# Vision tower: the down projection with channels as the fixed operand, and work moved from VectorE to ScalarE

## The edit

- `DN`: 128 (or 64 + 64) channels of `Wd` are now the fixed operand and 394 tokens stream past. Channels 0 to 127 take three matmuls into bank 0. The other 64 take two into bank 1: [high, rest] of the weights in the two halves of the columns against the high part of hidden, and [rest, high] of the weights (`wd[192:320]`) against the rest of hidden; the two halves are added when they are turned back.
- The banks then hold channels on partitions. ScalarE copies both to SBUF (`down_out`, in two slots of `hid`), and a new step `DT` for each image turns them back on TensorE: for each token group a transpose of 128 channels and an f32 matmul with `both_halves` (two stacked identities, which adds the two halves). VectorE adds `h` from there.
- The second step of the layer norms is done by ScalarE as x * rstd + (-mean * rstd); GpSimd makes that bias with two small operations. The copy of the values goes to ScalarE.
- Some scratch tiles are shared, and the list of steps is another one.

```diff
-                for q in range(4):
-                    a, t = divmod(q, 2)
-                    dst = bank_d[a][0:TR, t * C:(t + 1) * C]
-                    high, low = (hid[0:n, u % HID_SLOTS, x, column(q):column(q) + TR] for x in range(2))
-                    mm(dst, high, wd_high[0:n, m, :], start=u == 0 and t == 0, stop=False)
-                    mm(dst, high, wd_low[0:n, m, :], start=False, stop=False)
-                    last = mm(dst, low, wd_high[0:n, m, :], start=False, stop=u == UNITS - 1 and t == 1)
-                last.then_inc(pair_sem["DN"], 1)
+                high, low = (hid[0:n, u % HID_SLOTS, x, 0:FT] for x in range(2))
+                first, last_unit = u == 0, u == UNITS - 1
+                mm(bank_d[0][:, 0:FT], wd_high[0:n, m, 0:128], high, start=first, stop=False)
+                mm(bank_d[0][:, 0:FT], wd_low[0:n, m, :], high, start=False, stop=False)
+                mm(bank_d[1][:, 0:FT], wd[0:n, m, 128:256], high, start=first, stop=False)
+                mm(bank_d[0][:, 0:FT], wd_high[0:n, m, 0:128], low, start=False, stop=last_unit)
+                mm(bank_d[1][:, 0:FT], wd[0:n, m, 192:320], low, start=False, stop=last_unit
+                   ).then_inc(pair_sem["DN"], 1)
+
+            def turn_down(j, a, k):
+                step = ("DT", a, 0)
+                pe.wait_ge(pair_sem["down"], nth("down", j, 1))
...
+                for t in range(2):
+                    n, lo = LIVE[t], column(2 * a + t)
+                    nc.tensor.transpose(ring_bank(step)[0:n, t * C:t * C + 128], turned_down[0][:, lo:lo + n], ident32)
+                    last = mm(ring_bank(step)[0:n, t * C + 128:(t + 1) * C], turned_down[1][:, lo:lo + n], both_halves[:, :],
+                              start=True, stop=True)
+                last.then_inc(sem["DT"][a], 1)
...
+            def down_out(j, u, k):
+                if u < UNITS - 1:
+                    return
+                act.wait_ge(pair_sem["DN"], nth("DN", j, u))
+                for b in range(2):
+                    nc.scalar.activation(turned_down[b][:, 0:FT], bank_d[b][:, 0:FT], ACT.Copy
+                                         ).then_inc(pair_sem["down"], 1)
...
-                for t in range(2):
-                    nc.vector.tensor_scalar(xn[name][a][:, t, :], src[a][:, t, :], bna[name][a][:, t, 0:1], rs2[name][a][:, t:t + 1],
-                                            ALU.subtract, ALU.mult).then_inc(sem[name][a], 1)
...
+                for t in range(2):
+                    nc.scalar.activation(xn[name][a][:, t, :], src[:, t, :], ACT.Identity, scale=rs2[name][a][:, t:t + 1],
+                                         bias=work[name][a][:, t:t + 1]).then_inc(sem[name][a], 1)
```

More of the change, by code:

```diff
@@ L63 @@
 PE_STAGES = dict(EM=1, MEAN=1, VAR=1, XT=2, Q=3, K=3, V=1, S1=6, MT=1, S2=6, PV=3, OT=2,
-                 XT2=1, KV=2, LQ=1, KVT=1, GW=1, Y=1, XT3=1)
-MADE = dict(variance=2, ln2_rstd=RSQRT_STEPS, ln3_rstd=RSQRT_STEPS, tokens=2, neg_mean=3, rstd=RSQRT_STEPS, normed=1, x_high=1,
+                 XT2=1, KV=2, LQ=1, KVT=1, GW=1, Y=1, XT3=1, DT=1)
+MADE = dict(variance=2, ln2_rstd=RSQRT_STEPS + 2, ln3_rstd=RSQRT_STEPS + 2, tokens=2, neg_mean=3, rstd=RSQRT_STEPS, normed=1, x_high=1,
             x_low=1, x_turned=2, q_high=3, q_made=3, k_high=3, k_made=3,
@@ L70 @@
             patch_high=1, patch_low=1, h2=1, ln3=6,
-            ln3_high=1, ln3_low=2, x3_turned=1)
+            ln3_high=1, ln3_low=2, x3_turned=1, result=1)
 PAIR = dict(RT=1, CT=1, router=ROUTER_STEPS, router_exp=1, gates_turned=1, gate_rows=1, gate_lows=1, G=14, U=14, DN=14,
-            tanh=14, gated=14, upped=14, hidden=14, hidden_high=14, hidden_low=14, result=2, stored=1)
+            tanh=14, gated=14, upped=14, hidden=14, hidden_high=14, hidden_low=14, down=2, stored=1)
 READ_BY = dict(EM="tokens", MEAN="neg_mean", VAR="variance", XT="x_turned", Q="q_made", K="k_made",
@@ L78 @@
                XT2="x2_turned", KV="kv", LQ="gelu_q", KVT="gelu_kv", GW="kv_proj", Y="h2",
-               XT3="x3_turned", RT="router", CT="gates_turned")
+               XT3="x3_turned", DT="result", RT="router", CT="gates_turned")
 DOUBLE = ("S1", "S2")
@@ L98 @@
 ORDER_OF_STEPS = """
[L99 to L109, removed]
+    b.OT/1 CB/0 a.Q/0 a.Q/1 a.Q/2 SPLIT/0 CB/1 b.LN2S CB/2 DN/13 SPLIT/1 U/2 CB/3 b.EM b.EM_END a.XS
+    a.DT a.K/0 CB/4 a.K/1 G/3 CB/5 a.K/2 CB/6 b.MEAN b.LN2A DN/0 a.KV/1 SPLIT/2 U/3 b.VAR a.V G/4 CB/7
+    a.LQ a.S1/0 b.DT SPLIT/3 U/4 a.S1/1 a.KVT b.XT2 G/5 SPLIT/4 CB/8 a.S1/2 U/5 b.KV/0 a.KVM b.KV/1 b.N1
+    a.S1/3 G/6 b.LQ a.S1/4 U/6 b.XT SPLIT/5 b.XT/1 DN/1 G/7 a.S1/5 a.GW b.Q/0 U/7 SPLIT/6 b.Q/1 b.Q/2
+    DN/2 DN/3 b.K/0 b.K/1 b.KVT G/8 a.MT b.K/2 b.KVM b.V U/8 b.S1/0 DN/4 b.XS SPLIT/7 b.S1/1 CB/9 G/9
+    b.GW a.Y a.S2/0 U/9 DN/5 DN/6 SPLIT/8 a.LN3S CB/10 a.S2/1 a.S2/2 G/10 b.S1/2 DN/7 a.S2/3 U/10 CB/11
+    a.S2/4 SPLIT/9 b.S1/3 G/11 a.S2/5 b.Y U/11 SPLIT/10 a.LN3A b.S1/4 b.LN3S a.PV/0 a.PV/1 a.PV/2 G/12
+    b.S1/5 U/12 SPLIT/11 a.OT/0 a.OT/1 b.MT b.LN3A a.EM G/13 a.XT3 a.LN2S U/13 a.EM_END b.XT3 HL DN/8
+    SPLIT/12 b.S2/0 a.MEAN RT DN/9 ROUTE/0 b.S2/1 ROUTE/1 b.S2/2 G/0 DN/10 b.S2/3 a.VAR a.LN2A DN/11
+    SPLIT/13 U/0 b.S2/4 b.S2/5 DN/12 G/1 a.N1 ROUTE/2 ROUTE/3 U/1 a.XT2 b.PV/0 b.PV/1 b.PV/2 a.KV/0 a.XT
+    b.OT/0 a.XT/1 CT G/2
 """
@@ L134, in steps_before @@
         return []
+    if stage == "DT":
+        return [("DN", UNITS - 1, 0)]
     if stage == "PV":
@@ L214, in vit_tower @@
         wp_high, wp_low = sb("wp_high", [128, CIN, C], F16), sb("wp_low", [128, CIN, C], F16)
-        wd_high, wd_low = sb("wd_high", [128, UNITS, C], F16), sb("wd_low", [128, UNITS, C], F16)
+        wd = sb("wd", [128, UNITS, 448], F16)
+        wd_high, wd_rest, wd_again, wd_low = wd[:, :, 0:C], wd[:, :, C:256], wd[:, :, 256:320], wd[:, :, 320:448]
+        both_halves = sb("both_halves", [128, 64])
         wproj_high, wproj_low = sb("wproj_high", [128, 2, C], F16), sb("wproj_low", [128, 2, C], F16)
@@ L263, in vit_tower @@
         res = sb("res", [TR, 2, 2, C])
-        z, ez, s1, score, sf = (sb(n, [TR, 4, EXPERTS]) for n in ("z", "ez", "s1", "score", "sf"))
+        z, score, sf = (sb(n, [TR, 4, EXPERTS]) for n in ("z", "score", "sf"))
+        ez = s1 = z
         psum2 = sb("psum2", [TR, 16, 6])
         gs, rank, keep = (sb(n, [TR, 16]) for n in ("gs", "rank", "keep"))
-        gt, eq, eql, beats = (sb(n, [TR, 4, 4, 4]) for n in ("gt", "eq", "eql", "beats"))
+        gt, eq = (sb(n, [TR, 4, 4, 4]) for n in ("gt", "eq"))
+        eql, beats = eq, gt
         sm, mr = sb("sm", [TR, 4, 20]), sb("mr", [TR, 4, 20])
@@ L275, in vit_tower @@
         hid = sb("hid", [128, HID_SLOTS, 2, PT], F16)
+        turned_down = [hid[:, (UNITS - 2 + b) % HID_SLOTS, :, :].rearrange("p x n -> p (x n)").bitcast(F32) for b in range(2)]
         ring_pair = [ctx.enter_context(nc.psum_tensor(f"ring{n}", [128, 2, 512], F32)) for n in range(2)]
@@ L389, in vit_tower @@
                 (SPLIT_A, SPLIT, (w_high, w_low), SPLIT_A - AT0)]
-        staged, lo = [], 0
+        staged, down_pieces, lo = [], [], 0
         for place_of in room:
@@ L399, in vit_tower @@
         assert lo == SPLIT
-        staged += [(b[:, 0:2 * C].rearrange("p (m c) -> p m c", m=2), wd_high[:, 2 * n:2 * n + 2, :],
-                    wd_low[:, 2 * n:2 * n + 2, :], w_down[:, 2 * n:2 * n + 2, :])
-                   for n, b in enumerate((*cs, *th, gq[0][:, :, :].rearrange("p j n -> p (j n)")))]
+        for n, b in enumerate((*cs, *th, gq[0][:, :, :].rearrange("p j n -> p (j n)"))):
+            down = b[:, 0:2 * C].rearrange("p (m c) -> p m c", m=2)
+            down_pieces.append((down, wd_high[:, 2 * n:2 * n + 2, :], wd_low[:, 2 * n:2 * n + 2, :],
+                                wd_rest[:, 2 * n:2 * n + 2, :], w_down[:, 2 * n:2 * n + 2, :]))
         x16_flat = [b[:, :, :, :].rearrange("p x m n -> p (x m n)").bitcast(F32) for b in x16]
@@ L426, in _ @@
             for n, (full, _, _, src) in enumerate(staged):
+                sp.dma_start(full, src).then_inc(stage_in[0], 16)
+            for full, _, _, _, src in down_pieces:
                 sp.dma_start(full, src).then_inc(stage_in[0], 16)
@@ L456, in load_next, with store @@
                 sp.dma_start(xin[a][:, :, :], x[i + 1][:, :, a, :]).then_inc(loaded[a], 16)
-            def store(j, u, k):
-                if u < UNITS - 1:
+            def store(j, a, k):
+                if a == 0:
                     return
-                sp.wait_ge(pair_sem["result"], nth("result", j, 1))
+                sp.wait_ge(sem["result"][0], nth("result", j))
+                sp.wait_ge(sem["result"][1], nth("result", j))
                 sp.dma_start(out[j], res[:, :, :, :]).then_inc(pair_sem["stored"], 16)
@@ L490, in spread_max @@
                     sp.dma_start(qs[a][row:row + 1, :, :], mxt[a][y:HEADS:2, :]).then_inc(max_spread[a], 16)
-            walk(dict(MT=spread_max, XS=load_next, DN=store, CT=store_gates, CB=spread_gates))
```

(82 more changed lines are left out.)

## The program it belongs to

```
h  = tokens + softmax_attention(norm(tokens))
h  = h + linear_attention(layernorm(h))
z  = layernorm(h)                                   # over 192 channels
hidden = silu(z @ Wg + bg) * (z @ Wu + bu) * gate   # 16 experts x 96, and 192 shared: 1728
out = h + hidden @ Wd + gate @ bd                   # Wd: 1728 x 192
```

## Where the time went without the edit

| | before |
|---|---|
| median of three executions | 5015.52 us |
| the profiled execution, its span | 5012.88 us, 5011.1 us |
| busy share of the span: TensorE / VectorE / ScalarE / GpSimd | 97 / 87 / 66 / 54% |
| chain that ended last: share on TensorE | 90% |
| down projection on that chain (three lines of bank_d) | 6% + 6% + 6% |
| VectorE: norm's second step, 512 calls | 231.1 us, 492 ns each |
| VectorE: copy of the values, 128 calls | 70.5 us, 550 ns each |
| VectorE: result out of the banks, 128 calls | 64.5 us, 542 ns each |
| TensorE's longest wait (once, for the first patches) | 79.4 us |

### Profiler output for the unedited kernel

How to read it: one execution, slowest core, us unless ns; L and a number is a source line. 1 busy time by engine, 2 the same in 40 slices (tenths; PEclk the granted TensorE clock), 3 DMA queues, 4 the chain that set the end, 5 groups by cost and what they waited for, 6 DMA issues and landing times.

```text
span 5011.1 us, 143158 instructions
## 1 busy us (share of the span) xinstructions
PE 4858.5 (97%) x51968; PEld 3727.1 (74%) x51968; DVE 4372.4 (87%) x9843; ACT 3327.4 (66%) x6657; POOL 2713.0 (54%) x3556
## 2 busy tenths in 40 slices
PE   2899999999999999999999999999999999999998
PEld 1677777777777777777777777777777777777776
DVE  5688888888888888888888889888889888888886
ACT  1666766667667667667667667667667667666664
POOL 1455555555555555555555555555555555555553
PEclk8899999999999999999999999999999999999999
DMA  2112211212212212212112112121122121122111
GB/s 89 38 50 58 56 48 55 61 46 59 61 45 59 59 47 59 59 47 59 58 48 59 54 52 59 49 57 58 50 58 58 49 58 56 46 58 59 46 45 48
DMA packets 240444, 272.72 MB, mean 54 GB/s; under 512 B 33153, under 2 KB 232584, under 8 KB 239496
## 3 DMA queue, kind: packets, MB, share of 16 engines
q1 hardware_dynamic: 239752, 263.57, 18.2%
HBM read 241.56 MB, written 21.27 MB: 52 GB/s over the span
## 4 chain that ended last, share of the span: by engine, by line
PE 90%; issue 3%; DVE 2%; ACT 2%; DMA 1%; POOLq 1%; SPq 0%; POOL 0%; ACTq 0%; DVEq 0%
PE bank_g L1142 16%; PE bank_u L1142 14%; PE ring L1142 7%; PE bank_d L1418 6%; PE ring L1268 6%; PE bank_d L1419 6%; PE bank_d L1420 6%; PE ring L1226 4%; PE ring L1252 4%; PE ring L1177 3%; PE ring L1198 3%; PE ring L1155 2%; PE ring L1156 2%; PE ring L1157 2%; PE ring L1324 2%
## 5 line engine op out<-in xcount | busy, mean ns | idle before, releaser
L619 POOL TENSOR_TENSOR hid<-ga,hid 128x394 f16<-128x394 f32 (+1 forms) x896 | 871.9, 973 | 902.7 <-ACT hid L804 801.9
L1418 PE MATMUL bank_d<-wd_high,hid 128*100 128x192 f16 (+1 forms) x3584 | 894.0, 249 | 0.0
L1419 PE MATMUL bank_d<-wd_low,hid 128*100 128x192 f16 (+1 forms) x3584 | 882.1, 246 | 0.0
L1420 PE MATMUL bank_d<-wd_high,hid 128*100 128x192 f16 (+1 forms) x3584 | 882.0, 246 | 0.0
L921 DVE TENSOR_REDUCE mx<-ring 100x4 f16<-100x788 f32 x768 | 740.1, 979 | 83.5 <-PE ring L1226 80.3
L1142 PE MATMUL bank_g<-xp,w_high 128*128 128x394 f16 x2688 | 746.4, 332 | 8.5 <-DVE ga L1088 7.7
L1142 PE MATMUL bank_u<-xp,w_high 128*128 128x394 f16 x2688 | 743.1, 331 | 0.5 <-DVE ga L1107 0.4
L692 ACT ACTIVATE probs<-ring 100x800 f32<-100x800 f32 x768 | 613.9, 835 | 193.4 <-PE ring L1252 184.0
L792 ACT ACTIVATE th<-bank_g,half_gbias 128x394 f32<-128x394 f32 (+1 forms) x896 | 523.3, 584 | 241.2 <-PE bank_g L1142 232.3
L1111 DVE SCALAR_TENSOR_TENSOR ga<-th,ga 128x394 f32<-128x394 f32 (+1 forms) x896 | 598.2, 668 | 30.8
L1142 PE MATMUL bank_g<-xp,w_low 128*128 128x394 f16 x1792 | 591.9, 330 | 0.0
(11 more groups left out here) (208 smaller groups left out, 12120.4 us busy)
## 6 DMA issues: line engine op xcount, KB each, us to landing
xin<-in_x SPq DMA_DIRECT2D x128, 600.0 KB, 4.7
cs<-gates_turned SPq DMA_DIRECT2D x512, 147.8 KB, 2.9
cs<-gates_turned SPq DMA_DIRECT2D x512, 98.5 KB, 2.8
cs<-gates_turned SPq DMA_DIRECT2D x512, 49.2 KB, 2.7
out<-res SPq DMA_DIRECT2D x64, 300.0 KB
qs<-mxt SPq DMA_DIRECT2D x256, 2.3 KB
probs<-in_w_split SPq DMA_DIRECT2D x1, 1728.0 KB, 7.4
gates_turned<-ct SPq DMA_DIRECT2D x64, 24.6 KB, 1.5
```

The costliest lines, as they stand in the source:

```text
L619: nc.gpsimd.tensor_tensor(hid[0:n, u % HID_SLOTS, 1, 0:FT], ub[u % 2][0:n, 0:FT], hid[0:n, u % HID_SLOTS, 0, 0:FT], ALU.subtract).then_inc ...
L1418: mm(dst, high, wd_high[0:n, m, :], start=u == 0 and t == 0, stop=False)
L1419: mm(dst, high, wd_low[0:n, m, :], start=False, stop=False)
L1420: last = mm(dst, low, wd_high[0:n, m, :], start=False, stop=u == UNITS - 1 and t == 1)
```

## Measured

The kernel now needs 0.51% less time.

The kernel after takes 4988.91 us (median; 4988.57 to 4991.83) against 5015.52 (5010.78 to 5017.88). The ratio is 0.9949, 95% interval 0.9935 to 0.9964: 26.6 us faster, where 60 were forecast.

What follows compares the result with a forecast made beforehand. TensorE was taken to bound the kernel: 2.0 us per pair saved in DN less 1.03 for turning back, net 0.9 to 1.0, about 60 us over 64 pairs; predicted 4955 us, range 4920 to 4995.

Steps and rivals of the forecast that it cites:

- TensorE bounds the kernel: In one pair's period of 78.30 us TensorE is busy 78.01, VectorE 69.80, ScalarE 54.21, so TensorE's work sets the sum.
- The saving per unit of 0.14 us: DN on TensorE: twelve matmuls of 1.03 us become five totalling 0.83, plus 0.04 to 0.08; 2.0 us per pair saved.
- the turning back at 1.03 us per pair: TensorE's added cost: four transposes at 0.108 us and four f32 matmuls of 64 columns at about 0.15 per pair.
- The step that failed: TensorE's waits for VectorE: the moves make them rarer, but it hardly waits in steady state, so nothing was counted.
- A fall to 65 us of a pair's 77: VectorE's busy time after the moves take 231.1 + 70.5 us from it, 4.7 us per pair.
- The way to be slower that was named: ScalarE blocks on DN/13 and norm statistics; softmax and gates come late, costing 128 us: about 5085; slower had chance 0.07.
- Filling and draining were allowed 10 us: The new list can shift the fill and drain by some 10 us either way.

## Looking back

### Why the prediction was right about the gain and wrong about its size

The main cause of the gain is the down projection on TensorE. One unit took 1.03 us as twelve matmuls of 192 columns and takes 0.84 as five of 394, or 0.88 on the average of all 14. Over a pair, counted by the distance between the starts of neighbouring matmuls, DN fell from 14.52 to 12.25 us and the turning back added 1.11: 1.16 us net, 74 us over 64 pairs. With the down projection put back alone the kernel took 5098.05 us, 109 more, of which 80 are these two steps.

The main cause of the missing 47 us (74 less the 26.6 measured) is a collision between VectorE and GpSimd at one place of the new list. GpSimd's 2.47 us operation on image a's patches runs under VectorE's multiply, which then takes 1.70 us instead of 0.57; the last keys come late, and TensorE waits 0.7 us more in nearly every pair (0.69 to 1.41 us for the step ahead and the wait; 46 us over 64 pairs). With that operation moved to where GpSimd idles, all work kept, the wait went and the kernel took 4947.47 us; with most of it left out, 4946.20. Some 6 us more went into filling: the gates' first transposes start at 220.7 us instead of 215.1. (The 74, 46 and 6 are of the two profiled executions, whose spans differ by 21.1 us; the medians differ by 26.6.)

Point by point:

- TensorE bounds the kernel, so its work decides: right. In the two kernels in which that GpSimd operation was moved or mostly left out, TensorE's steps other than DN, DT and the one ahead of the values sum to 60.51 us per pair, and to 60.48 before the change.
- The saving per unit of 0.14 us was too careful (measured 2.27 / 14 = 0.16); the turning back at 1.03 us per pair was 0.08 too low. Net 1.16 instead of 0.9 to 1.0.
- The step that failed: the prediction said of TensorE's waits for VectorE that the moves make them rarer, and that TensorE "hardly waits in steady state, so I count nothing". That was a fact of the old list. The new list added one wait for VectorE, 0.72 us per pair, 46 us in all.
- Behind it stands a second miss: the moves took 301.6 us from VectorE, but its busy time fell by 39 us only, since the multiply alone, an unchanged instruction, grew by 244.5 us under GpSimd's operations. A fall to 65 us of a pair's 77 was forecast; the trace shows 69.8. Most of this growth holds nobody up: with the operation moved to where GpSimd idles the multiply is still busy 772.3 us instead of 842.7, and TensorE's wait is gone. What cost time is the one meeting right ahead of the keys. Before the change the same GpSimd operation met a multiply too (0.56 us longer), at a place where TensorE did not wait.
- The moves were still needed in the new list: undone there, the kernel took 5084.98 us, 96 more. And the down projection alone, on the old list, gave 16 us (4999.38), with new waits for ScalarE, VectorE and a DMA. With moves, new list and no collision it gave 68 (4947.47). How the 52 us between these divide between the moves and the list is open.
- The way to be slower that was named, waits for ScalarE's new work that leave TensorE idle some 2 us per pair, did not come: the wait is for VectorE.
- Filling and draining were allowed 10 us; the 6 measured lie inside.

The predicted 4955 us is close to what the kernel takes without the collision: a gain of 60 was forecast, and 68 came there.

### What to carry to other kernels

That one engine is busy 97% and hardly waits, as TensorE was here, belongs to the order of steps and not only to the work: price a change of its work by starts of neighbouring instructions, and count a new order as a risk of its own, with a sum for one wait per period. When work is moved off an engine, check that its busy time falls by as much; here 301.6 us were taken away and 39 came off. A long operation of GpSimd is to be placed by two rows, the multiply of VectorE beside it and the idle time of GpSimd's own queue: 7 us later it cost 83 us, at a place with slack it gave 41.

### What the runs showed of the hardware

VectorE's multiply with both operands in SBUF (line 1151) is not slowed in proportion under GpSimd; it is held until about the end of GpSimd's current operation. Over all multiplies of 128 rows between 500 and 4500 us, those that began with GpSimd idle took 0.57 us. The others were longer by what GpSimd's operation had left, less 0.14 us, but for one kind told below. In the changed kernel 0.573 us left gave 0.428 more (patches), 0.552 gave 0.408 (the residual); before the change 0.459 gave 0.314, and 0.700 gave 0.558; with under 0.1 us left nothing was added (medians of 52 to 105 cases each). The share of multiplies that were lengthened rose from 39% to 76%. The same operation with one operand in PSUM (line 1147) kept its mean of 618 and 617 ns.

It goes the other way too: where the multiply came first, GpSimd waited. Its rest of a hidden unit takes 0.936 us with no multiply under way at its start; in the kernel with the moves undone it took 1.242 us with 0.453 of the multiply left, and 1.344 with 0.552 (medians of 61 and 60 cases). That is again what was left, less 0.14.

One GpSimd operation is an exception: the power of 100x2 elements of the norms (line 551) had 0.566 us left when the multiply began, in 53 cases of the kernel with the moves undone, and the multiply took 0.571 us. Why it holds nothing up is open.

The Trainium skill says on its page SBUF — State Buffer, section "Who interferes with whom", that a VectorE instruction with two SBUF inputs contends with a GpSimd instruction that reads SBUF and one with at most one SBUF input does not, and it calls the shared ports an exclusive lock. The traces agree, with 0.57 to 1.70 us for the first kind and 617 ns throughout for the second, but for that power, which reads SBUF and did not hold the multiply up.
